# Attention with a quantised projection: the order of two semaphore waits ahead of a step's first exponential

### What does this kernel compute?

```python
# x: (4, 2048, 256) float32; Wq, Wk, Wv, Wo, rhs: (256, 256); 16 heads of 16
def _L0_attn_ref(x, Wq, Wk, Wv, Wo, bo):
    q, k, v = split_heads(x @ Wq), split_heads(x @ Wk), split_heads(x @ Wv)
    scores = jnp.einsum('bhqd,bhkd->bhqk', q, k) * HEAD ** (-0.5)
    scores = jnp.where(causal, scores, -jnp.inf)
    weights = jax.nn.softmax(scores, axis=-1)
    out = jnp.einsum('bhqk,bhkd->bhqd', weights, v)
    return out.transpose(0, 2, 1, 3).reshape(B, S, N_EMBD) @ Wo + bo

x = x + _L0_attn_ref(_layernorm(x), Wq, Wk, Wv, Wo, bo)
x = x + _L0_ffn_ref(_layernorm(x), rhs)      # rows and columns scaled to +-127, rounded, multiplied
```

### What was edited?

The wait for the `prob` buffer moves from the head of the step to behind the wait for the scores of its first head. By its description, ACT then waits at a step's first head for the buffer in a separate instruction and for the scores on the exponential itself. Nothing is added or taken away.

```diff
             for it in range(ITS):
                 for k, n in enumerate(WIDE):
                     g = it * NSTEP + k
-                    if g >= PRING:
-                        act.wait_ge(p_free, g - PRING + 1)
-
                     if g == 0:
                         act.wait_ge(A.stored[0], NC // 2 * A.STORES)
...
                         i = it * NS + G * k + h
                         act.wait_ge(s_ready, i + 1)
+                        if h == 0 and g >= PRING:
+                            act.wait_ge(p_free, g - PRING + 1)
                         nc.scalar.activation(prob[g % PRING][:, h, 0:n], PS[:, SB + i % RING, 0:n],
                                              ACT.Exp, scale=by).then_inc(exp_done, 1)
```

### What does the profiler show before the change?

How to read it: one execution, slowest core, us unless ns; L and a number is a source line. 1 busy time by engine, 2 the same in 40 slices (tenths; PEclk the granted TensorE clock), 3 DMA queues, 4 the chain that set the end, 5 groups by cost and what they waited for, 6 DMA issues and landing times.

```text
span 1766.9 us, 39723 instructions
## 1 busy us (share of the span) xinstructions
PE 1626.8 (92%) x16319; PEld 614.8 (35%) x16319; DVE 1530.2 (87%) x1825; ACT 1374.0 (78%) x2622; POOL 312.5 (18%) x366
## 2 busy tenths in 40 slices
PE   6999999999999999999999999999999999897964
PEld 4455443333333333333333333333333333343433
DVE  4777779999999999898989899999999999477687
ACT  2333349898888988888889898989898989687852
POOL 5333300111111111111110101010101010224331
PEclk9999989999999999999999999999999999999986
DMA  3444310101010111111111111110101141055542
GB/s 116 145 133 125 96 61 16 48 17 48 17 48 24 41 32 33 33 33 33 32 33 32 40 35 36 35 38 26 47 18 47 52 117 48 26 147 143 154 121 78
DMA packets 103497, 106.14 MB, mean 60 GB/s; under 512 B 20112, under 2 KB 86932, under 8 KB 103316
## 3 DMA queue, kind: packets, MB, share of 16 engines
q1 hardware_dynamic: 103316, 103.60, 20.2%
HBM read 60.52 MB, written 42.47 MB: 58 GB/s over the span
## 4 chain that ended last, share of the span: by engine, by line
PE 39%; DVE 35%; ACT 8%; issue 2%; DMA 1%; POOL 0%; SPq 0%; ACTq 0%; DVEq 0%; POOLq 0%
DVE pmax L400 29%; PE psum L1055 16%; PE psum L1035 9%; PE psum L308 6%; ACT prob L1218 6%; PE psum L322 2%; PE psum L327 2%; DVE pblk L400 2%; PE psum L1092 2%; DMA V<-ust 1%; ACT L1218 1%; DVE V L1324 1%; ACT L1190 1%; DVE V L1347 1%; PE psum L1116 0%
## 5 line engine op out<-in xcount | busy, mean ns | idle before, releaser
L1218 ACT ACTIVATE prob<-psum 128x512 f32<-128x512 f32 (+1 forms) x2304 | 1193.7, 573 | 172.0 <-PE psum L1035 140.6
L400 DVE TENSOR_REDUCE pmax<-psum 128x2 f32<-128x1024 f32 (+1 forms) x960 | 1107.4, 1215 | 71.4 <-PE psum L308 33.8
L1055 PE MATMUL psum<-prob,V 128*32 128x256 f32 x8704 | 698.1, 393 | 0.0
L1035 PE MATMUL psum<-Q,K 50*128 50x512 f16 (+3 forms) x2560 | 434.5, 351 | 40.3 <-ACT prob L1218 33.6
L1263 POOL TENSOR_SCALAR_AFFINE_SELECT prob<-prob 128x512 f32<-128x512 f32 x256 | 159.7, 635 | 1193.8 <-ACT prob L1218 1193.6
L308 PE MATMUL psum<-K,Q 48*128 48x512 f16 x1536 | 293.4, 385 | 17.5 <-DVE pmax L400 17.5
L1055 PEld LDWEIGHTS psum<-prob,V 128*32 128x32 f32 x8704 | 171.9, 108 | 280.3 <-issue 219.3
L1035 PEld LDWEIGHTS psum<-Q,K 50*128 50x128 f16 x2560 | 119.2, 93 | 257.3 <-ACT prob L1218 205.7
L308 PEld LDWEIGHTS psum<-K,Q 48*128 48x128 f16 x1536 | 71.1, 92 | 312.0 <-DVE pmax L400 170.4
L400 DVE TENSOR_REDUCE pblk<-psum 128x8 f32<-128x1024 f32 x128 | 152.5, 1216 | 1.9 <-PE psum L327 0.9
L327 PE MATMUL psum<-K,Q 48*128 48x512 f16 (+3 forms) x1024 | 126.5, 299 | 0.0
(11 more groups left out here) (107 smaller groups left out, 731.9 us busy)
## 6 DMA issues: line engine op xcount, KB each, us to landing
f_x<-in_L_attn_x SPq DMA_DIRECT2D x32, 512.0 KB, 3.6
unnormalised<-ust SPq DMA_DIRECT2D x64, 256.0 KB, 3.0
q_parts<-part SPq DMA_DIRECT2D x64, 128.0 KB
k_parts<-part SPq DMA_DIRECT2D x64, 128.0 KB
Q<-q_parts SPq DMA_DIRECT2D x128, 64.0 KB, 2.4
K<-k_parts SPq DMA_DIRECT2D x128, 64.0 KB, 2.1
out<-V SPq DMA_DIRECT2D x16, 512.0 KB, 3.4
f_us<-unnormalised SPq DMA_DIRECT2D x28, 256.0 KB
```

The source lines that it names most:

```text
L400: nc.vector.tensor_reduce(to, of, axis=AX.X, op=ALU.max).then_inc(M.mx_free, 1)
L1035: m = nc.tensor.matmul(PS[:, SB + (i + half) % RING, at:at + n], K[it % 2][rows, pair, kb * P:(kb + 1) * P], Q[it % 2][rows, pair, (c + 1) ...
L1055: m = nc.tensor.matmul(PS[32 * h:32 * h + 32, UB, to:to + n], V[:, it // NG * NT + kb, col:col + 32], prob[(it * NSTEP + k) % PRING][:, h, ...
L1218: nc.scalar.activation(prob[g % PRING][:, h, 0:n], PS[:, SB + i % RING, 0:n], ACT.Exp, scale=by).then_inc(exp_done, 1)
```

### What were the times without the change?

| | before |
|---|---|
| time, median of 3 | 1768.75 us |
| span of the profiled execution | 1766.9 us |
| PE busy | 1626.8 us (92%) |
| DVE busy | 1530.2 us (87%) |
| ACT busy | 1374.0 us (78%) |
| POOL busy | 312.5 us (18%) |

### What was expected?

No engine alone was taken to bound the attention stage; its chain lay mostly on DVE's maxima and PE. First heads' 7 us, less DVE's third, left 4 to 5 us off 1768.75: 1764 us, range 1756 to 1770 us.

### Faster or slower?

The edit hardly moved the run time (-0.49%).

| | before | after |
|---|---|---|
| time, median of 6 | 1769.79 us (1767.35 to 1774.41) | 1761.03 us (1760.14 to 1763.47) |
| ratio, 95% interval | | 0.9951 (0.9935 to 0.9967) |
| span of the profiled execution | 1766.9 us | 1759.1 us |
| ACT idle until scores arrive, before exponentials | 140.6 us | 143.6 us |
| DVE idle before the row maxima | 71.4 us | 62.5 us |

The change made the kernel 8.8 us faster, half a per cent. In the profile PE is TensorE, DVE is VectorE, ACT is ScalarE and POOL is GpSimd; `[0.45 <-PE psum L1035]` behind a row means that the engine stood idle 0.45 us before it, until that work of PE was done. A step's first head is the first of its four exponentials. The page after answers to the earlier trace rows; three lines went out above the exponential and two came in, so its line is L1217 now.

A forecast was written before the change was run, and what follows sets the result against it.

The forecast's parts named there:

- the buffer's wait never binds: Attention step: PE multiplies the values that free the buffer before it writes the same step's scores; no size was given.
- the separate wait for the scores costs about 0.06 us: First head's exponential, line 1217: scores' start to exponential 0.48 us, against 0.42 us at a third head with one wait.
- is met during the exponential before: ACT's queue at first heads: the separate wait is met early, so the first head costs what the third does.
- How often the wait reaches the end: Chain of waits: 106 us of exponentials, some 180, two thirds estimated to be first heads; 120 x 0.06 = 7 us.
- a third by my estimate: DVE, idle only 71.4 us before its maxima, takes back a third of the 7 us, leaving 4 to 5 us.
- The way to the other side: Separate buffer wait holds up unbroken ACT: 0.03 us on 330 of 576 steps, 10 us more, 1779 us; slower by over 0.5%: 0.07.

### Why the prediction came out right in its direction and low in its size

The prediction said 1764 us, 4.75 us less than 1768.75, in a range of 1756 to 1770 us. Measured were 1761.03 us against 1769.79, 8.8 us less. The main cause of that gain: before, the wait for the scores stood as an instruction of its own ahead of the exponential of each step's first head (the first of the four in a step), and the exponential started 480 ns after its scores began; with that wait on the exponential itself it is 415 ns. These 65 ns shortened the loop between ACT and PE, on which DVE's row maxima waited, and a steady iteration went from 84.88 to 84.35 us. Over 15 iterations, of which the first alone gained 1.4 us, it was 9.2 us.

- That the buffer's wait never binds: right. With that wait left out of the changed kernel an iteration took 84.34 us, the same.
- That the separate wait for the scores costs about 0.06 us, read by comparing a step's first head with its third: right, 0.065 us. Made to stand alone at the third head as well, it cost the same there (489 ns from scores to exponential at both), and the kernel took 1777.15 us against 1767.53.
- That the buffer's wait, now the separate one, is met during the exponential before: right. In the median it begins 107 ns after the start of that exponential.
- How often the wait reaches the end, "120 x 0.06 = 7 us", by counting exponentials on the chain of waits: this is the term that was mis-sized. As a count of the chain it was fair: of 140 exponentials on it between 240 and 1560 us, 100 are first heads. But it put at nothing every first head that the chain does not name. From the steps' own lengths, all first heads together gained 0.79 us an iteration, some 12 us over 15 iterations: seven steps gave 0.065 to 0.068 us each, 0.46 us, and eleven more gave 0.015 to 0.037 us each, 0.32 us. Among these eleven are the steps in which the chain names only PE: half steps of 1.14 us that take 1.11 us once the exponential comes in time. With the old order put back at six steps whose first heads are on the chain in every iteration, an iteration lost 0.32 of its 0.53 us, and with the old order at the other thirty 0.18.
- That DVE takes back "a third by my estimate": right in kind, and in size too, 0.26 of the 0.79 us an iteration. The prediction did not work the third out, so that its size fits is luck. It came about place by place and not as a share of each gain. In 46.21 us of an iteration DVE worked without a pause of over 0.07 us, before and after, and there it took back everything; where DVE stood idle for want of maxima, its stalls shrank (0.75 to 0.68, 0.48 to 0.41, 0.71 to 0.49, 2.18 to 2.12 us), and that is the gain that was left. Two thirds of some 12 us are 8 us, near the measured 8.8.
- The way to the other side, a separate buffer wait that holds up an ACT that runs without a break: it did not happen. With a met wait at all four heads, 1716 more of them, a steady iteration took 84.34 us and the kernel 1761.13 us.

What stays open: 0.03 us of an iteration's gain (0.53 less 0.32 and 0.18) is in neither part of the split by steps, and the projection and the last phase differ by some us from one profile to the next with the same code.

### What carries over to other kernels?

Where an instruction needs two waits, let the one that ends last sit on the instruction and the one that is always met early stand alone; it is then passed while the engine still works on the instruction before. To size such a delay, look at the stalls of the engine that waits in the end and at the length of a steady period: a short wait in a loop of two engines can hide in pieces of the chain that carry the other engine's name. Discount a gain for another engine place by place: all of it where that engine works without a pause, nothing where it stands idle and waits for the work that comes earlier now. That the waiting engine's idle time fell by the whole gain says nothing about it, as its busy time did not change.

### What did the runs show of the hardware?

- A binding wait that stood alone took 17 ns in ACT's records, and the exponential behind it started 50 ns after its end. With the wait on the exponential itself, scores to exponential was 65 ns shorter.
- A separate wait that is already met cost nothing on ACT that a steady iteration shows: with 572 fewer or 1716 more of them it was 84.34 us, against 84.35 us.
- That wait stands in the records 107 ns, in the median, after the start of an exponential that lasts 597 ns or less, so ACT's queue goes on while ACT computes. The Trainium skill, page "Advanced Engine Details and Errata", section "Sequencer Loop", says that engine instructions are pushed into a queue, and it lists the readiness of semaphores as what they then wait for; the trace agrees as far as these 107 ns go.
- In the run with the scores' wait separate at the third head too, PE stood idle once for 1.94 us, and then its granted clock was 0.50 (1.2 GHz) for 6 us, and eight of the values' matmuls took 1.08 us instead of 0.64; after a pause of 1.88 us at the same place in the kernel before it stayed at 1.00.
